# Rows in order of position, second half of the gates split and interleaved, four E buffers, and the weights' low half on VectorE

## The edit

Five things change together.

- Rows are loaded, stored and added as the residual one to a partition (row t*128+p), in pieces of 1 KB; what ScalarE and VectorE write out of PSUM (h, n) becomes contiguous, and the gates read n with a stride of four instead (`in_order`).
- The low half of A moves from GpSimd to VectorE, two pieces behind the product with adj, and E gets four buffers instead of two.
- The negated sines: the high half is written by ScalarE out of PSUM, a second instruction for each window; GpSimd makes only the low half, in three cuts. The stacks for the distances have 24 columns instead of 128.
- The gates of feature half 1 are computed by row halves: the first behind the gates of feature half 0, the second around the next batch's conv1 and ahead of its messages. All their VectorE steps end before the next batch's windows.
- Statistics, normalising, transposing and splitting of the next batch's rows move out of the mixing and the transform back, into the gates. Passing runs three steps behind the mixing instead of two.

The diff, cut:

```diff
         def load_rest(sp, b):
-            sp.dma_start(xrow[ROWS // FOUR:P, 0:FOUR, :], x[b, ROWS:HALF, :].rearrange("(p r) d -> p r d", r=FOUR)).then_inc(x_in, 16)
-            sp.dma_start(xrow[:, FOUR:2 * FOUR, :], x[b, HALF:N, :].rearrange("(p r) d -> p r d", r=FOUR)).then_inc(x_in, 16)
+            sp.dma_start(xrow[ROWS:P, 0, :], x[b, ROWS:P, :]).then_inc(x_in, 16)
+            sp.dma_start(xrow[:, 1:T, :], x[b, P:N, :].rearrange("(t p) d -> p t d", p=P)).then_inc(x_in, 16)
...
-        E = sb("E", [P, 2, HALF])
+        E = sb("E", [P, E_RING, HALF])
...
-        def by_rest(row, h):
-            return row.rearrange("p (n r) -> p r n", r=FOUR)[:, 2 * h:2 * h + 2, :]
+        def in_order(row, h):
+            return row.rearrange("p (r n) -> p n r", r=FOUR)[:, h * P:(h + 1) * P, :]
...
-        BANK_HN, BANK_R, BANK_Z, BANK_IN = (6, 7), (2, 3), (4, 5), (0, 1)
+        BANK_HN, BANK_R, BANK_Z, BANK_IN = ((6, 7), (6, 6)), ((2, 3), (7, 7)), ((4, 5), (2, 2)), ((0, 1), (3, 3))
...
+                    lo = 2 * k * P
+                    sp.dma_start(out[b, lo:lo + 2 * P, :].rearrange("(t p) d -> p t d", p=P), out_rows(k)).then_inc(stored[k], 16)
...
-                    for dst, src, done in ((XN_hi, X_hi, act_x), (XN_lo, X_lo, x_done)):
...
+                for lo, hi in MINUS:
+                    pool.wait_ge(x_done, CHUNKS * b + hi)
...
-                for j in range(PIECES):
-                    pool.wait_ge(act_ahi, PIECES * b + j + 1)
-                    nc.gpsimd.tensor_tensor(a_lo[:, j % T], E[:, j % 2], a_hi[:, j % T], ALU.subtract).then_inc(pool_alo, 1)
...
-                    nc.scalar.activation(by_rest(h_hi[:, p, c], h), ps[:, BANK_H[2 * c + h], :].rearrange("p (r n) -> p r n", r=2),
-                                         ACT.Relu).then_inc(act_h, 1)
+                    nc.scalar.activation(h_hi[:, p, c, h * HALF:(h + 1) * HALF], ps[:, BANK_H[2 * c + h], :], ACT.Relu).then_inc(act_h, 1)
...
+                    nc.scalar.activation(XN_hi[:, :, IN_CHUNK * j:IN_CHUNK * j + n].rearrange("p (c f) w -> p c f w", c=C),
+                                         ps[:, BANK_DFT[j % 4], 0:C * REAL * n].rearrange("p (c f w) -> p c f w", c=C, w=n)[:, :, sine(1):REAL],
+                                         ACT.Copy, scale=-1.0).then_inc(act_minus, 1)
...
-                    wait(act, pool_alo, PIECES * b + j - 1)
-                    nc.scalar.activation(E[:, j % 2], ps[:, BANK_DIST[j % 2], :], ACT.Exp,
+                    wait(act, a_low, PIECES * b + j + 1 - E_RING)
+                    nc.scalar.activation(E[:, j % E_RING], ps[:, BANK_DIST[j % 2], :], ACT.Exp,
...
+                reset_gate(0, 0)
+                reset_gate(0, 1)
+                update_gate(0, 0)
+                update_gate(0, 1)
+                if not last:
+                    for t in range(4):
+                        normalised(b + 1, t)
+                candidate(0, 0)
+                candidate(0, 1)
+                if not last:
+                    for t in range(4, T):
+                        normalised(b + 1, t)
+                hidden_gate(1, 0)
+                reset_gate(1, 0)
+                update_gate(1, 0)
+                candidate(1, 0)
+                if not last:
+                    hidden(b + 1, 1 - p, 0)
+                    hidden(b + 1, 1 - p, 1)
+                hidden_gate(1, 1)
+                reset_gate(1, 1)
+                if not last:
+                    conv1_high(b + 1)
+                update_gate(1, 1)
+                candidate(1, 1)
+                if not last:
+                    message(b + 1)
...
+                def low(j):
+                    dve.wait_ge(act_ahi, PIECES * b + j + 1)
+                    nc.vector.tensor_tensor(a_lo[:, j % T], E[:, j % E_RING], a_hi[:, j % T], ALU.subtract).then_inc(a_low, 1)
...
-                    window_low(b, 1)
-                    gate_low(b - 1, 1 - p, 1, 0)
...
                 weigh(1)
-                if not last:
-                    norm_stats(b + 1, range(4))
                 weigh(2)
+                low(0)
                 unit(0)
-                if not last:
-                    norm_stats(b + 1, range(4, T))
                 weigh(3)
+                low(1)
                 weigh(4)
+                low(2)
                 unit(1)
...
                 nmp_low(0)
-                if not last:
-                    hidden(b + 1, 1 - p, 0)
                 turned_even()
                 even_results()
-                if not last:
-                    hidden(b + 1, 1 - p, 1)
                 results()
+                nmp_low(1)
                 scaled(0)
...
-                    if 2 <= s < 2 + T:
-                        passing(s - 2)
+                    if 3 <= s < 3 + T:
+                        passing(s - 3)
...
+                for which in ("hn", "r", "z", "in"):
+                    second(0, which)
                 if not last:
+                    transposed(b + 1, 0)
+                    transposed(b + 1, 1)
+                second(1, "hn")
+                second(1, "r")
+                if not last:
                     conv1(b + 1, 1 - p)
+                second(1, "z")
+                second(1, "in")
+                if not last:
                     messages(b + 1, 1 - p)
```

More of the change, by code:

```diff
@@ L81, in build @@
     ADJ_RING = 4
+    E_RING = 4
     ROWS = NODES + 3
@@ L1039, in minus @@
             def minus(b):
-                for half, (lo, hi) in enumerate(((0, WINDOWS // 2), (WINDOWS // 2, WINDOWS))):
-                    ready = CHUNKS * b + (T // 2 if half == 0 else CHUNKS)
-                    for dst, src, done in ((XN_hi, X_hi, act_x), (XN_lo, X_lo, x_done)):
[L1044 to L1048, removed]
+                for lo, hi in MINUS:
+                    pool.wait_ge(x_done, CHUNKS * b + hi)
+                    cut = slice(IN_CHUNK * lo, min(IN_CHUNK * hi, WINDOWS))
+                    n = cut.stop - cut.start
+                    for c in range(C):
+                        f = c * REAL + sine(1)
+                        nc.gpsimd.tensor_tensor(XN_lo[:, c * SINES:(c + 1) * SINES, cut], X_lo[:, f:f + SINES, cut],
+                                                minus_one[:].unsqueeze(2).to_broadcast([P, SINES, n]), ALU.mult).then_inc(pool_minus, 1)
             def message_low(b):
@@ L1057, in body @@
                 minus(b)
-                for j in range(PIECES):
-                    pool.wait_ge(act_ahi, PIECES * b + j + 1)
-                    nc.gpsimd.tensor_tensor(a_lo[:, j % T], E[:, j % 2], a_hi[:, j % T], ALU.subtract).then_inc(pool_alo, 1)
-                    if j == 5 and not last:
-                        norm(b + 1)
+                if not last:
+                    norm(b + 1)
                 for m in range(C):
@@ L1068, in body @@
                                                 cand[:, h], ALU.subtract).then_inc(pool_d, 1)
-                    if m == 0 and not last:
-                        message_low(b + 1)
+                if not last:
+                    message_low(b + 1)
             nc.gpsimd.memset(minus_one[:], -1.0).then_inc(minus_set, 1)
@@ L1169, in nmp, with hidden_gate, reset_gate, update_gate @@
                         if h == 0 and d == 1:
-                            act.wait_ge(pool_alo, PIECES * (b + 1))
-                        nc.scalar.activation(by_rest(n_hi[d], h), ps[:, BANK_NMP[h][d], :].rearrange("p (r n) -> p r n", r=2), ACT.Copy,
+                            act.wait_ge(a_low, PIECES * (b + 1))
+                        nc.scalar.activation(n_hi[d][:, h * HALF:(h + 1) * HALF], ps[:, BANK_NMP[h][d], :], ACT.Copy,
                                              scale=1.0 / ASCALE).then_inc(act_nmp, 1)
+                def hidden_gate(m, h):
+                    i = 4 * b + 2 * m + h
+                    act.wait_ge(pe_hn, i + 1)
+                    if m == 1:
+                        act.wait_ge(g_res, i - 1)
+                    nc.scalar.activation(cand[:, h], ps[:, BANK_HN[m][h], :], ACT.Identity, bias=gate_b[:, 4 + m:5 + m],
+                                         scale=0.5 / WSCALE).then_inc(act_hn, 1)
+                def reset_gate(m, h):
+                    i = 4 * b + 2 * m + h
+                    act.wait_ge(pe_r, i + 1)
+                    if m == 1:
+                        act.wait_ge(g_rh, i - 1)
+                    nc.scalar.activation(tr[:, h], ps[:, BANK_R[m][h], :], ACT.Tanh, bias=gate_b[:, m:m + 1],
+                                         scale=0.5 / WSCALE).then_inc(act_r, 1)
+                def update_gate(m, h):
+                    i = 4 * b + 2 * m + h
+                    act.wait_ge(pe_z, i + 1)
+                    if m == 1:
+                        act.wait_ge(g_mix, i - 1)
+                    nc.scalar.activation(tz[:, h], ps[:, BANK_Z[m][h], :], ACT.Tanh, bias=gate_b[:, 2 + m:3 + m],
+                                         scale=0.5 / WSCALE).then_inc(act_z, 1)
+                def candidate(m, h):
```

(230 more changed lines are left out.)

129 lines of the change are left out of this document (46 added, 83 removed).

## The program it belongs to

```python
h = relu(layernorm(x))                                    # per row
hc = relu(bn1(conv1(h)))                                  # kernel 1: 256 -> 256
hc = bn2(conv2(hc))                                       # 17 taps along the rows
x_conv = relu(hc + h)
s = h @ w_se.T + b_se                                     # 3 numbers per row
A = exp(-|s_n - s_m|^2) * adj                             # 1024 x 1024
x_nmp = A @ relu(h @ w_msg.T + b_msg)
gi = [x_conv, x_nmp] @ w_ih.T + b_ih; gh = h @ w_hh.T + b_hh
r = sigmoid(gi_r + gh_r); z = sigmoid(gi_z + gh_z); n = tanh(gi_n + r * gh_n)
out = x + (1 - z) * n + z * h
```

## The kernel as it stood

| | |
|---|---|
| median of three runs | 2522.23 us (2518.84 to 2525.44) |
| profiled execution | 2520.17 us, span 2518.4 us, mean granted clock 0.94 |
| TensorE (PE) busy | 2104.4 us, 84% |
| VectorE (DVE) busy | 1639.3 us, 65% |
| ScalarE (ACT) busy | 1070.6 us, 43% |
| GpSimd (POOL) busy | 685.4 us, 27% |
| chain that ended last | PE 35%, issue 25%, DVE 22%, POOL 13%, ACT 3% |

### Its profile

The page is one execution under the profiler, slowest core; times in us unless marked ns, Lnnn a source line. Parts: engine busy times, 40 slices in busy tenths (PEclk is TensorE's granted clock), DMA queues, the critical chain, the costliest instruction groups (busy, mean ns, idle before and its releaser), DMA issues.

```text
span 2518.4 us, 54950 instructions
## 1 busy us (share of the span) xinstructions
PE 2104.4 (84%) x21584; PEld 1354.7 (54%) x21584; DVE 1639.3 (65%) x3549; ACT 1070.6 (43%) x1819; POOL 685.4 (27%) x606
## 2 busy tenths in 40 slices
PE   6968888888888888988888888888879788888897
PEld 5756464545646455564645456464545645455563
DVE  4357757584775758576575847757485775758574
ACT  2456334343534435353344435334343533435342
POOL 1005141322414133241413224141332413133240
PEclk7889999999999999999999999999999999999998
DMA  6422021110302011030201103021110302111020
GB/s 213 125 80 69 9 85 35 55 56 19 102 9 89 30 53 60 18 102 16 83 30 58 53 19 102 9 85 34 51 61 18 102 9 86 35 51 60 17 69 34
DMA packets 81720, 144.35 MB, mean 57 GB/s; under 512 B 9241, under 2 KB 26009, under 8 KB 81434
## 3 DMA queue, kind: packets, MB, share of 16 engines
q1 hardware_dynamic: 77931, 137.72, 17.5%
q10 hardware_dynamic: 3504, 2.79, 0.5%
HBM read 118.78 MB, written 21.70 MB: 56 GB/s over the span
## 4 chain that ended last, share of the span: by engine, by line
PE 35%; issue 25%; DVE 22%; POOL 13%; ACT 3%; DMA 1%; SPq 0%; DVEq 0%; POOLq 0%; ACTq 0%
PE ps L1692 25%; POOL a_lo L1061 10%; DVE spectrum L1391 4%; PE ps L1738 3%; DVE h_lo L1250 2%; POOL spectrum L1047 2%; DVE E L1537 2%; DVE a_hi L1348 2%; DVE c2f L1515 1%; PE ps L1756 1%; DVE a_hi L1342 1%; DVE work L1391 1%; DVE spectrum L1356 1%; DVE spectrum L1388 1%; DVE LT L1537 1%
## 5 line engine op out<-in xcount | busy, mean ns | idle before, releaser
L1061 POOL TENSOR_TENSOR a_lo<-E,a_hi 128x512 f16<-128x512 f32 x256 | 331.3, 1297 | 454.0 <-ACT a_hi L1140 454.0
L1833 PE MATMUL ps<-spectrum,wf_hi 128*128 128x65 f16 x7936 | 410.2, 195 | 47.1 <-DVE work L1388 46.2
L1833 PEld LDWEIGHTS ps<-spectrum,wf_hi 128*128 128x128 f16 x7936 | 392.9, 98 | 69.9 <-DVE work L1388 53.1
L1833 PE MATMUL ps<-spectrum,wf_lo 128*128 128x65 f16 x3968 | 395.4, 195 | 0.0
L1833 PEld LDWEIGHTS ps<-spectrum,wf_lo 128*128 128x128 f16 x3968 | 367.4, 98 | 26.1 <-issue 1.0
L1067 POOL TENSOR_TENSOR a_hi<-h_hi,a_lo 128x512 f32<-128x512 f16 x64 | 73.2, 1164 | 1005.6 <-ACT a_lo L1206 1005.6
L1131 ACT ACTIVATE E<-ps,nsq 128x512 f32<-128x512 f32 x256 | 174.1, 687 | 324.6 <-POOL a_lo L1061 264.9
L1377 DVE SCALAR_TENSOR_TENSOR E<-E,adj 128x512 f32<-128x512 f32 x256 | 176.3, 694 | 161.4 <-ACT E L1131 158.5
L1820 PE MATMUL ps<-a_hi,m_hi 128*128 128x512 f16 x512 | 202.0, 394 | 36.8 <-DVE xc L1388 36.8
L1820 PE MATMUL ps<-a_lo,m_hi 128*128 128x512 f16 x512 | 200.7, 392 | 0.0
L1820 PE MATMUL ps<-a_hi,m_lo 128*128 128x512 f16 x512 | 200.1, 391 | 0.0
(11 more groups left out here) (220 smaller groups left out, 4539.3 us busy)
## 6 DMA issues: line engine op xcount, KB each, us to landing
adj<-in_adj_t SPq DMA_DIRECT2D x256, 256.0 KB, 2.6
xrow<-in_x SPq DMA_DIRECT2D x16, 512.0 KB
tr<-in_x SPq DMA_DIRECT2D x32, 256.0 KB, 2.7
out<-c2f SPq DMA_DIRECT2D x32, 256.0 KB, 2.3
out<-tr SPq DMA_DIRECT2D x32, 256.0 KB, 2.9
xrow<-in_x SPq DMA_DIRECT2D x16, 484.0 KB
c2f<-in_x SPq DMA_DIRECT2D x32, 242.0 KB
w_raw<-in_weights SPq DMA_DIRECT2D x34, 128.0 KB, 3.5
```

The lines of the kernel that those rows point to most:

```text
L1061: nc.gpsimd.tensor_tensor(a_lo[:, j % T], E[:, j % 2], a_hi[:, j % T], ALU.subtract).then_inc(pool_alo, 1)
L1833: ins = nc.tensor.matmul(dst, wt[:, w, m * P:(m + 1) * P], data[:, v, 0:WINDOWS], start=(n == 0), stop=(n == count - 1))
```

## Timing with the edit

Change in run time: +22.0%.

The changed kernel takes 3076.94 us (3075.53 to 3078.76, four runs) against 2520.72 us for the kernel before, measured beside it: a ratio of 1.2204 (1.2182 to 1.2225). The profiled execution has a span of 3077.0 us and a mean granted clock of 0.83, where it was 0.94.

A forecast was written before the change was run, and what follows sets the result against it. The prediction took TensorE to bound the kernel, with idle gaps: 14.6 us of waits plus 4 estimated, less 2, about 17 us in each of 16 batches, 270 us in all, gives 2250 us, between 2165 and 2350.

The forecast's parts named there:

- the sum: Per batch: 14.6 us of named waits plus 4 estimated, 2 taken back; about 17 us in 16 batches, 270 us.
- TensorE's own work stays the same: TensorE, per batch: busy 124.96 of 148.75 us; the change wins idle time (23.8 us) and some clock, hardly more.
- at a stride of four a little slower as well: Gates' reads of n on TensorE: a little slower, named only within the case against the gain, without a size.
- the other side: Mixing: VectorE's subtractions wait for ScalarE, holding banks 1.5 us in 16 pieces; about 2540 us; same 0.02, slower 0.04.
- a higher clock as gaps close: TensorE: mean granted clock 0.94, 0.64 where the windows wait; some won back, within an estimated 4 us a batch.
- 104 were predicted: VectorE, per batch: 11.0 us of subtractions come, about 5.2 of strided writes go; 97.75 becomes about 104 us.
- the next rows' split: TensorE's wait for VectorE's split in the transform back: 4.8 us a batch goes, as the split moves away.
- exp: Wait of the distances for exp: 3.0 us a batch goes; GpSimd's low half leaves the ring, now twice as deep.
- the first mixing results: TensorE's wait at the mixing: 3.2 us a batch goes; VectorE had stood 8.4 us in statistics for rows still loading.
- The 3.6 us at the windows: TensorE's wait at the windows: 3.6 us a batch goes, since the last gates no longer stand among them.
- ScalarE's second eviction: Windows: a second ScalarE eviction for each, with the embedding now ahead of them; 2 us a batch taken back for both.
- Smaller waits and the clock: TensorE, per batch: an estimated 4 us won from smaller waits and from matmuls at a higher clock.

## Looking back

### Why the prediction was wrong

The prediction was 2250 us, faster; the kernel took 3076.94, 22% slower. The main cause is one operand that the sum left out: the gates' matmuls read n (x_nmp of the reference) with neighbouring columns 512 bytes apart, and such a read holds TensorE for 0.864 us per 512 columns instead of 0.216.

- **The step that failed: that TensorE's own work stays the same.** The sum took the gaps in TensorE's time away and left its busy time as it was. There are 72 reads of n in each of 16 batches, so 1152 x (0.864 - 0.216) = 746 us came on top, on the engine that bounds the kernel. With n written at a stride and read contiguously again, and nothing else undone, the kernel takes 2214.64 us: 862 us less than the changed one. The kernel before, with the contiguous writes of n and these reads alone put in, takes 3354.32 us in one run, 836 us more than without them.
- **The diff was misread.** The prediction spoke of reads "at a stride of four a little slower as well", in its sentence on the other side, with no price of their own. The rearrangement gives a step of 256 elements in runs of four, not a step of four. The pattern that it believed in would have been dear too, if less so: with the gates reading n at a step of four elements, an interval of 0.45 us was measured and a kernel time of 2450.72 us in one run, a little below the kernel before and still above the range of 2165 to 2350. A hint lay in the profile before: the very same step of four elements doubled VectorE's write of the low half of h, 1325 ns against 684 for the same instruction with a contiguous write in the changed kernel (the profile before has 687 for another one of this size). A changed operand of the bounding engine had to be priced first, or the range opened for it.
- **The clock went the other way.** The prediction counted on a higher clock as gaps close. During a block of 36 slow reads, with TensorE busy throughout by the trace, the granted clock fell from 1.00 to 0.50, and the reads of xc (x_conv) behind it stood 0.42 us apart until it rose. That accounts for most of what the 746 us leave over. By the two traces TensorE is busy for 2945.3 us in the changed kernel and for 2053.0 with contiguous reads, 892 us more. Of these, 746 are the reads of n and about 131 the 1152 reads of xc, which hold TensorE for 380 us in all against 249, by their starts; the other 15 lie in other matmuls. Against this TensorE is idle for 28 us less, 131.7 against 160.0 us: with contiguous reads it waits 25.0 us for xc and 4.7 us for n from VectorE, two waits that the changed kernel doesn't show. Together that is 864 us, the difference of the two spans.
- **The prediction's other side did not happen:** VectorE, waiting for ScalarE with each subtraction, was to hold up the mixing and lose the gain again. The low half of A took 684 ns on VectorE, as estimated (0.69 us); VectorE was busy for 100.13 us of a batch of the changed kernel, where 104 were predicted, and no wait in the mixing is in the list of TensorE's waits any more. That sentence's own sum doesn't come out either: 1.5 us in each of 16 pieces is 24 us a batch, more than the 17 that were to be lost, so it would give more than 2540 us.
- **The rest of the sum came out close, in part by luck.** With the reads made contiguous, the change wins 303 us against the kernel timed beside it, 2518.12 us, or 19 us a batch, where 17 were predicted. One batch went from 148.75 to 127.89 us, with TensorE idle for 8.8 instead of 23.8 us, at a granted clock of 1.00. The waits for the next rows' split, for exp and for the first mixing results are gone, 11.0 us a batch by the prediction's figures. The 3.6 us at the windows did not go: TensorE still waits there, up to 3.2 us at once, for VectorE, which makes the embedding of the distances between the messages and the first window; for that and for ScalarE's second eviction the sum had taken back 2 us. Smaller waits and the clock, estimated at 4 us, made up for it: of the 20.9 us by which that batch is shorter some 10 are left for them, 5.8 of these in TensorE's busy time.

The Trainium skill, Advanced Engine Details and Errata, SBUF Cachelines, says that the memory has lines of 16 bytes, that at least two hits on a line are needed to absorb its latency, and that another line for each access is penalised. The last part agrees with the traces (0.86 to 0.92 us from a step of 16 bytes on). Two hits were not enough for this operand: at a step of 8 bytes, two elements of float16 to a line, the interval is 0.45 us and not 0.216; only at 4 bytes, or in runs of four neighbours, it is 0.22. The measurement decides.

What stays open: what the strided writes cost by themselves in the faster kernel, since its waits for xc and n were not separated by a run, and why the granted clock falls while the trace shows TensorE busy. Nor did a run undo the stacks of 24 columns alone, around which the traces show TensorE held longer: with contiguous reads a distance matmul starts 0.125 us after the mixing matmul ahead of it and holds TensorE for 0.317 us (from 1216.42 to 1216.74 us), where the kernel before, with the same neighbours and 128 columns, has 0.034 and 0.216 (from 1225.32 to 1225.53). For 256 of them that is an estimated 49 us, which this part of the change may have cost.

### What to carry to other kernels

Before counting gaps, check every access pattern that the change gives to the engine that bounds the kernel, and write out the step of its innermost dimension in bytes: for a moving operand of float16 in SBUF the interval of a matmul was that of a contiguous read up to a step of 4 bytes, twice as long at 8 and about four times from 16 on. A reordering has to be paid somewhere, and here a strided write was much cheaper than a strided read on TensorE. The write takes some 0.6 to 0.8 us more for 512 columns on VectorE or ScalarE, once; the read takes 0.65 us more on the bounding engine, and the gates repeat it nine times on average for each half of each buffer (72 reads of eight halves). And when one part of a change with five parts spoils it, undoing that part alone shows both what it cost and what the others are worth.

### What the runs showed of the hardware that was not expected

- The interval of a matmul with 512 columns of float16 depends on the step of its moving operand: 0.216 us contiguous, 0.22 at 4 bytes, 0.45 at 8, 0.90 at 16, 0.92 at 32, 0.86 at 128 and 512 bytes (32 and 128 at a granted clock of 0.50 alone). Runs of four neighbours with 256 bytes between the runs cost nothing (0.22).
- The interval of 0.86 us is the same at a granted clock of 1.00 and of 0.50.
- During such a block the granted clock fell to 0.50 though the trace shows TensorE busy without a gap. A block of 36 reads at 0.45 us, 16.24 us long and as busy, kept 1.00, and so did a batch with contiguous reads and TensorE busy for 119.12 of 127.89 us.
